# Linear-attention layers of a vision tower: query products on 64-row tiles, output products of two chunks on four 64x64 tiles, second norm in the same stage

**Trace summary.** The page is one execution under the profiler, slowest core; times in us unless marked ns, Lnnn a source line. Parts: engine busy times, 40 slices in busy tenths (PEclk is TensorE's granted clock), DMA queues, the critical chain, the costliest instruction groups (busy, mean ns, idle before and its releaser), DMA issues.

```text
span 862.3 us, 22006 instructions; the slowest of 8 cores (857.3 to 862.3 us)
## 1 busy us (share of the span) xinstructions
PE 779.7 (90%) x8959; PEld 457.5 (53%) x8959; DVE 481.7 (56%) x819; ACT 563.0 (65%) x1092; POOL 281.1 (33%) x273
## 2 busy tenths in 40 slices
PE   6979999889899997998999899998989996989994
PEld 3546676533576764455744664485358434543442
DVE  4566666536566674266755582657266656353431
ACT  1566776578576765766777668677767776356662
POOL 4044555303345553030600240052006000255663
PEclk9979999989699998999999999999999998799997
DMA  4070000000000000000000000000000000546762
GB/s 94 5 201 20 17 20 14 3 0 2 18 16 19 20 11 1 1 26 27 1 1 1 2 1 1 0 2 1 1 1 1 1 1 1 112 105 127 147 152 49
DMA packets 31914, 26.29 MB, mean 30 GB/s; under 512 B 19829, under 2 KB 30453, under 8 KB 31654
## 3 DMA queue, kind: packets, MB, share of 16 engines
q1 hardware_dynamic: 31422, 24.78, 12.8%
q10 hardware_dynamic: 392, 0.09, 0.1%
HBM read 20.08 MB, written 1.81 MB: 25 GB/s over the span
## 4 chain that ended last, share of the span: by engine, by line
PE 72%; ACT 14%; DVE 6%; issue 4%; POOL 1%; DMA 0%; POOLq 0%; ACTq 0%; DVEq 0%; SPq 0%
PE psum L234 9%; PE psum L395 8%; PE psum L386 8%; PE psum L764 6%; PE psum L1656 5%; PE psum L1665 4%; PE psum L1230 3%; ACT probT L859 3%; PE psum L1241 3%; ACT prob L866 3%; PE psum L1144 2%; PE psum L1219 2%; PE psum L789 2%; PE psum L1361 2%; PE psum L713 2%
## 5 line engine op out<-in xcount | busy, mean ns | idle before, releaser
L943 POOL TENSOR_TENSOR ssb<-ssb,smax 128x784 f32<-128x784 f32 x64 | 96.1, 1502 | 113.3 <-DVE smax L918 113.0
L234 PE MATMUL psum<-KS,spread 128*128 128x396 f32 (+1 forms) x240 | 102.0, 552 | 8.0 <-ACT KS L247 2.8
L253 ACT ACTIVATE rs<-psum,rows 128x396 f32<-128x396 f32 (+1 forms) x128 | 74.5, 589 | 52.7 <-PE psum L234 49.0
L859 ACT ACTIVATE probT<-psum 128x392 f32<-128x392 f32 x128 | 57.2, 496 | 51.4 <-PE psum L764 51.1
L1723 ACT ACTIVATE hid<-psum,mv 128x396 f32<-128x396 f32 x128 | 65.2, 591 | 34.0 <-PE psum L1656 34.0
L1321 POOL TENSOR_TENSOR qs<-raw,qm 99x512 f32<-99x512 f32 x16 | 17.2, 1077 | 205.2 <-DVE qm L1291 205.2
L386 PE MATMUL psum<-XN,w1p 64*128 64x396 f32 (+1 forms) x384 | 75.8, 520 | 5.8 <-ACT hid L415 3.5
L1744 DVE SCALAR_TENSOR_TENSOR pos<-psum,mv,KS 128x396 f32<-128x396 f32 x64 | 39.9, 629 | 68.7 <-PE psum L1665 59.6
L415 ACT ACTIVATE hid<-psum,lv 128x396 f32<-128x396 f32 x128 | 63.3, 609 | 21.8 <-PE psum L386 21.7
L234 PEld LDWEIGHTS psum<-KS,spread 128*128 128x128 f32 x240 | 45.2, 206 | 59.2 <-issue 18.7
L764 PE MATMUL psum<-ident,prob 113*128 113x113 f32 x512 | 66.8, 276 | 8.5 <-issue 3.8
(11 more groups left out here) (215 smaller groups left out, 1511.0 us busy)
## 6 DMA issues: line engine op xcount, KB each, us to landing
KS<-moe_weights SPq DMA_DIRECT2D x128, 99.0 KB, 3.4
Y<-qk SPq DMA_DIRECT2D x224, 12.2 KB
lw<-in_lin_w SPq DMA_DIRECT2D x4, 512.0 KB, 10.3
pos<-in_positions SPq DMA_DIRECT2D x1, 1584.0 KB, 10.9
out<-raw SPq DMA_DIRECT2D x14, 99.0 KB
tw<-in_tok_w SPq DMA_DIRECT2D x2, 512.0 KB, 5.7
rel<-in_rpb_rev SPq DMA_DIRECT2D x49, 3.1 KB, 2.5
mw<-in_moe_w SPq DMA_DIRECT2D x1, 520.0 KB
```

The lines of the kernel that those rows point to most:

```text
L234: pe.matmul(banks[var_banks[k % NV]][:, 0:width], spread[:, :], square_of(k), start=True, stop=True).then_inc(s_var, 1)
L253: act.activation(rs[:, (it * CH + k) % RS, 0:width], banks[var_banks[k % NV]][:, 0:width], ACT.Abs_reciprocal_sqrt, bias=eps).then_inc(s_r ...
L859: act.activation(probT[:, g % 2, m, :, :].rearrange("p j (c n) -> p (j c) n", c=2), banks[4 + m].rearrange("p (x n) -> p x n", n=C)[:, :, ...
L943: pool.tensor_tensor(ssb[:, i % 3, :, :], ssb[:, i % 3, :, :], smax[:, i % 3, :].unsqueeze(2).broadcast_to([P, U, WIN]), ALU.subtract).the ...
```

**Timings so far.**

| | before |
|---|---|
| median of 3 runs | 864.27 us (863.45 to 865.09) |
| profiled execution: its time | 864.11 us |
| profiled execution: span of the slowest core | 862.3 us (cores 857.3 to 862.3) |
| mean granted TensorE clock per core | 0.958 to 0.963 |
| TensorE busy / ScalarE / VectorE / GpSimd | 90% / 65% / 56% / 33% |
| chain that ended last: TensorE / ScalarE / VectorE | 72% / 14% / 6% |

**Reference program.**

```python
for l in range(L):                                   # L = 4
    h = _ln(x, g1[l], b1[l])
    q = (h @ Wq[l]).reshape(b, s, H, DH).transpose(0, 2, 1, 3)
    ...                                              # k, v the same way
    q = jax.nn.softmax(q, axis=-1) * scale           # over the 8 features of a head
    k = jax.nn.softmax(k, axis=-2)                   # over the tokens
    ctx = jnp.einsum('bhnd,bhne->bhde', k, v)
    attn = jnp.einsum('bhnd,bhde->bhne', q, ctx)
    attn = attn.transpose(0, 2, 1, 3).reshape(b, s, d)
    x = x + attn @ Wo[l] + bo[l]
    h = _ln(x, g2[l], b2[l])
    x = x + jax.nn.gelu(h @ W1[l] + bf1[l], approximate=False) @ W2[l] + bf2[l]
```

**Patch.** The query products of an image take one 64-row tile with 64 columns of weights; the products of two chunks are made in neighbouring steps and share banks 6 and 7, chunk parities crossed, and are copied out after the second. The output products of two chunks are four products on the four 64x64 tiles, and `mix` is kept as two 64-column halves. The second norm (variances, roots, scaling) is written into the stage of the output products, and `exponential` of the last chunk moves from `queries` to the end of `context`.

```diff
@@ -1090,21 +1090,21 @@
-            rk = sbl("rk", [P, 1])
+            rk = sbl("rk", [P, 2])
-            mix = sbl("mix", [P, P])
+            mix = sbl("mix", [P, 2, C])
-            qT = sbl("qT", [P, 2, CW])
+            qT = sbl("qT", [P, 4, CW])
-                "q", "qmax", "qev", "qsub", "qexp", "qsum", "qrcp", "qnrm", "qt", "qtev", "out", "res")}
+                "q", "qmax", "qev", "qsub", "qexp", "qsum", "qrcp", "qnrm", "qt", "qtev", "out", "res", "sqa", "sqd")}
@@ -1178,8 +1178,8 @@
             def chunk_at(i):
-                k, r = divmod(i - LAG, 2)
-                return k if r == 0 and 0 <= k < CH else None
+                j, e = divmod(i - LAG, 4)
+                return 2 * j + e if e < 2 and 0 <= j < CH // 2 else None
             def exponential(act, it, k):
                 act.wait_ge(sl["qsub"], it * CH + k + 1)
@@ -1221,14 +1221,20 @@
                             last.then_inc(sl["kv"], 1)
                         k = chunk_at(i)
                         if k is not None:
-                            if k >= 2:
-                                pe.wait_ge(sl["qev"], done(k - 2))
+                            e = k % 2
+                            if e:
+                                pe.wait_ge(sl["q"], done(k - 1))
+                            elif k:
+                                pe.wait_ge(sl["qev"], done(k - 1))
                             else:
-                                pe.wait_ge(sl["exp"], it * CH + 7 + k)
+                                pe.wait_ge(sl["exp"], it * CH + CH)
                             for n in range(TPC):
                                 a = k * CW + n * TT
-                                last = pe.matmul(banks[6 + k % 2][0:TT, n * P:(n + 1) * P], XN[:, a:a + TT],
-                                                 lw[:, it, LW["q"]:LW["q"] + P], start=True, stop=True)
+                                for h in range(2):
+                                    r, o = slice(h * C, (h + 1) * C), (e * TPC + n) * C
+                                    last = pe.matmul(banks[6 + (h ^ e)][0:TT, o:o + C], XN[r, a:a + TT],
+                                                     lw[r, it, LW["q"] + h * C:LW["q"] + (h + 1) * C],
+                                                     start=True, stop=True)
                             last.then_inc(sl["q"], 1)
                         g = i - LAG
                         if g >= 0:
@@ -1252,17 +1258,21 @@
                             act.wait_ge(sl["ctx"], it * NQ + i - 3)
                             act.activation(kv_of(i), banks[i % 4][0:TT, :], ACT.Copy).then_inc(sl["kvev_act"], 1)
                         k = chunk_at(i)
-                        if k is not None:
+                        if k is not None and k % 2:
                             act.wait_ge(sl["q"], done(k))
                             if k >= 2:
                                 act.wait_ge(sl["qsub"], done(k - 2))
-                            act.activation(raw_queries(k), banks[6 + k % 2][0:TT, :], ACT.Copy).then_inc(sl["qev"], 1)
+                            for e in range(2):
+                                act.activation(raw[:, :, :].rearrange("p e (n s c) -> p (e n) s c", n=TPC, s=2)[:, :, e, :],
+                                               banks[6 + e][0:TT, :].rearrange("p (n c) -> p n c", c=C),
+                                               ACT.Copy).then_inc(sl["qev"], 1)
                         k = chunk_at(i - 2)
                         if k is not None and k < CH - 2:
                             exponential(act, it, k)
                     act.wait_ge(sl["ctx"], it * NQ + NQ)
                     act.activation(gram[:, :], banks[4][:, 0:C], ACT.Copy).then_inc(sl["gram"], 1)
                     exponential(act, it, CH - 2)
+                    exponential(act, it, CH - 1)
                 @block.vector
                 def _(dve):
@@ -1281,11 +1291,14 @@
                     dve.wait_ge(sl["exp"], it * CH + CH)
                     dve.tensor_reduce(ksum1[:, :], ksum[:, :], op=ALU.add, axis=AX.X).then_inc(sl["sum"], 1)
                     dve.wait_ge(sl["sum"], it + 1)
-                    dve.reciprocal(rk[:, :], ksum1[:, :]).then_inc(sl["rk"], 1)
+                    for h in range(2):
+                        for o in range(2):
+                            dve.reciprocal(rk[o * C:(o + 1) * C, h:h + 1], ksum1[h * C:(h + 1) * C, :])\
+                                .then_inc(sl["rk"], 1)
                     for i in range(NQ + LAG):
                         k = chunk_at(i)
                         if k is not None:
-                            dve.wait_ge(sl["qev"], done(k))
+                            dve.wait_ge(sl["qev"], it * CH + k // 2 * 2 + 2)
                             if k >= 2:
                                 dve.wait_ge(sl["qsub"], done(k - 2))
                             dve.tensor_reduce(qm[:, k % 2, :], raw_queries(k).rearrange("p (g d) -> p g d", d=HD),
@@ -1301,10 +1314,11 @@
                     for h in range(2):
                         r = slice(h * C, (h + 1) * C)
                         dve.tensor_tensor(ctm[r, r], banks[5][r, P:P + C], bdmask[r, r], ALU.mult).then_inc(sl["mask"], 1)
-                    dve.wait_ge(sl["rk"], it + 1)
+                    dve.wait_ge(sl["rk"], 4 * (it + 1))
                     dve.wait_ge(sl["mix"], it + 1)
-                    dve.tensor_scalar(mix[:, :], banks[5][:, 0:P], rk[:, :], QSCALE, ALU.mult, ALU.mult)\
-                        .then_inc(sl["mixev"], 1)
+                    for h in range(2):
+                        dve.tensor_scalar(mix[:, h, :], banks[5 - h][:, 0:C], rk[:, h:h + 1], QSCALE, ALU.mult, ALU.mult)\
+                            .then_inc(sl["mixev"], 1)
                     for k in (CH - 2, CH - 1):
                         normaliser(k)
@@ -1326,65 +1340,154 @@
                     for k in (CH - 2, CH - 1):
                         normalised_probs(k)
-            def queries(block, it):
+            def queries_and_norm(block, it, norms):
+                PAIRS_Q = CH // 2
                 def done(k):
                     return it * CH + k + 1
+                def normed(k):
+                    return norms * CH + k + 1
+                def turned_queries(k):
+                    return qT[:, k % 4, :]
+                def out_bank(k):
+                    return banks[(2 if k % 4 < 2 else 4) + k % 2]
+                def square_of(k):
+                    return KS[:, k * CW:(k + 1) * CW]
                 @block.tensor
                 def _(pe):
-                    for i in range(CH + 2):
-                        if i < CH:
-                            pe.wait_ge(sl["qnrm"], done(i))
-                            if i >= 2:
-                                pe.wait_ge(sl["qtev"], done(i - 2))
+                    def turns(j):
+                        for k in (2 * j, 2 * j + 1):
+                            pe.wait_ge(sl["qnrm"], done(k))
+                            if j:
+                                pe.wait_ge(sl["qtev"], done(k - 2))
                             for n in range(TPC):
-                                last = pe.transpose(banks[i % 2][:, n * TT:(n + 1) * TT],
-                                                    probs(i)[:, n * P:(n + 1) * P], ident[0:TT, 0:TT])
+                                last = pe.transpose(banks[k % 2][:, n * TT:(n + 1) * TT],
+                                                    probs(k)[:, n * P:(n + 1) * P], ident[0:TT, 0:TT])
                             last.then_inc(sl["qt"], 1)
-                        if i == 0:
-                            pe.wait_ge(sl["gram"], it + 1)
-                            pe.matmul(banks[5][:, P:P + C], lw[:, it, LW["v"]:LW["v"] + P], gram[:, :], start=True, stop=True)\
-                                .then_inc(sl["heads"], 1)
-                        if i == 1:
-                            pe.wait_ge(sl["mask"], 2 * it + 2)
-                            pe.matmul(banks[5][:, 0:P], ctm[:, :], lw[:, it, LW["o"]:LW["o"] + P], start=True, stop=True)\
-                                .then_inc(sl["mix"], 1)
-                        k = i - 2
-                        if k >= 0:
-                            pe.wait_ge(sl["qtev"], done(k))
-                            if k >= 2:
-                                pe.wait_ge(sl["res"], done(k - 2))
-                            if k == 0:
-                                pe.wait_ge(sl["mixev"], it + 1)
-                            pe.matmul(banks[2 + k % 2][:, 0:CW], mix[:, :], qT[:, k % 2, :],
-                                      start=True, stop=True).then_inc(sl["out"], 1)
+                    def outs(j):
+                        pe.wait_ge(sl["qtev"], done(2 * j + 1))
+                        if j == 0:
+                            pe.wait_ge(sl["mixev"], 2 * it + 2)
+                        if j >= 2:
+                            pe.wait_ge(sl["res"], done(2 * j - 3))
+                        for e in range(2):
```

(113 more changed lines are left out.)

**Outcome.** New time over old: 1.073, so slower.

| | before | after |
|---|---|---|
| median | 864.27 us (863.45 to 866.07) | 928.62 us (926.58 to 942.39) |
| ratio after / before | | 1.073, 95% interval 1.071 to 1.074 |
| span of the slowest core, profiled execution | 862.3 us | 926.8 us |
| granted TensorE clock, mean per core | 0.958 to 0.963 | 0.881 to 0.918 |

What follows compares the result with a forecast made beforehand. The prediction took ScalarE's order to bind: 3.8 us in `context` plus 4.7 in the tail, 8.5 us per layer, 34 for four, shaved to 31 for overlapping hand-offs, giving 895 us, 8 in 10 between 878 and 908.

Steps and rivals of the forecast that it cites:

- The step that failed: Whole layer: TensorE ends most waits before the change, but ScalarE's rewritten order binds after it; no size given.
- ScalarE's order in the stage of the context products: In `context`: copying two chunks together exposes GpSimd's latency before the exponentials, ending the last copy 3.8 us later per layer.
- The tail: From the last copy to gelu: late `mix` and fixed-order norm rounds put first gelu at 23.0 us, before 18.3: 4.7 lost.
- the 22 us that merging the norm was to bring at best: Layer tails: if ScalarE's waits fall into slack, 5.5 us of variances leave each, giving 842 us; chance of faster 0.07.
- the gain of nothing: Query products in `context`: less TensorE work there gains nothing on its own.

**Why the prediction missed.**

The direction was right and the size was not: 895 us were forecast (878 to 908), 928.6 measured.

**The main cause of the outcome is TensorE's clock.** The query products, split into twice as many of 64 columns, hold the granted clock at 0.50 through the stage of the context products in 20 of 32 layers, once it has fallen there. The stage then takes 44.5 us instead of 32.2; with the tail (from there to gelu), such a layer costs 11.9 us more than one left alone. With three such layers of four that is 36 us of the 64. Putting the old 128-column products back in the changed kernel gave 898.7 us (30 us back); the split products alone, in the kernel of before, gave 926.4 us.

**The step that failed** is the first: "TensorE ends most waits before the change, but the change rewrites the order on ScalarE, and I expect that order to bind", with "Less TensorE work there gains nothing on its own". It took TensorE's speed as fixed and put a cost of the tiles at nothing, and asked only what ScalarE's order would do. In a layer with the clock down, TensorE is busy 34.00 of 34 us and binds again, with ScalarE idle over half of the time. Before the change every core had kept clock 1.00 there, so no row of the page warned of it; a question to ask was what shorter products would do in a stage that TensorE filled (20.23 of 20.30 us).

**ScalarE's order in the stage of the context products: mechanism right, size too large.** The paired copies were said to expose GpSimd's latency there and cost 3.8 us a layer. At full clock the stage went from 30.2 to 32.2 us: 2.0. The waits were there (1.41 and 0.95 us ahead of the exponentials). The pairing is what costs it: with the tiles alone, unpaired, the stage took 30.2 us at full clock, and paired but with the old products 32.5. The pairs came 5.7, 6.6 and 6.1 us apart, where 6.2, 7 and 7 were forecast. A likely reason is that each copy was charged 0.60 us, its duration, while copies in a row start 0.5 us apart. (One sum in that step, 1.9 + 2 x 1.07, is 4.04 and not 4.05, which changes nothing.)

**The tail: the path right, the number partly luck.** In the layers whose context stage kept its clock, `mix` (the weights of the output products) was ready 7.7 us after the last copy of queries (7.3 forecast), the first residual began after 10.1 (9.8) and the first gelu after 23.6 to 24.1 in eleven of twelve (23.0). The tail was said to lose 4.7 us a layer and lost 5.5 or more (17.0 to 22.5). But TensorE's clock fell to 0.50 in every one of these tails (mean 0.72 to 0.78), which the forecast had put at nothing; how long this tail takes at full clock no run shows. With the old context stage and the new tail the kernel took 879.7 us: the merged tail does cost by itself, but there too the clock fell in all 32 tails. With the last two exponentials moved behind the first two copies of the turned queries it took 872.2 us. Of these 7.5 us, about 1 us a layer, 4 in all, is the order at a like clock (tails of 18.7 against 19.9 us at a mean of 0.91); the rest is that the clock now stayed up in 14 tails. That the long wait for `mix` lets the clock fall fits these two runs but was not tested by itself. Of the 22 us that merging the norm was to bring at best, nothing was left: even in those 14 tails it took 17.5 us, against 17.0.

**The tiles' own gain.** At full clock a chunk took 0.85 us where it had taken 0.97, 1.0 us a layer. With the tiles alone the stage stayed at 30.2 us even at full clock, its first products starting 0.5 us later; so the gain of nothing was right, and only the cost of nothing was wrong. The Trainium skill, TensorEngine Tiling (Array Packing), section Theoretical Speedup, gives "Up to 2×" for a dimension of 64 or less. By that row 0.97 us would become 0.49 at best, an estimate; the trace has 0.85. With the same split over all 128 rows a chunk needed 1.46 us at full clock and 2.75 at half, where the tiles needed 0.85 and 1.52. The tiles gained 1.7x to 1.8x on the split, and the split had cost 1.5x.

**What starts the fall is not settled.** Restoring the shorter pause ahead of the first query products (1.04 us instead of 1.58) left 19 of 32 layers with the clock down, against 20, and 928.7 us. With the old products and the new order the clock still fell in six layers, but was back within 4 us. With the old products, the old order and the shorter pause it fell in none. So the split is needed for the long stretch, but the tiles with the shorter pause and no pairing were not run; which layers fall differs between cores that do the same work, and no run here tells why.

**What to carry to other kernels.**

Before splitting products in a stage that TensorE bounds, ask what the split does to its clock as well as to its work: look at the granted clock of the stage, not only at busy time, since a TensorE at half clock looks 100% busy. Compare layers and cores that do the same work within one trace, and read the clock of every stage of the ones that look unharmed: here they had lost it in the tail. Compare like with like: a chunk's time from start to start is not the step that a chain of waits shows (0.97 against 0.87 us for the same products). Where stages are merged, write down for each engine which instruction stands behind which wait: two exponentials ahead of a copy were worth 7.5 us, about half of it by way of the clock.

**What the runs showed of the hardware.**

A clock of 0.50 lasted 44 us (about 406 to 450 us on core 0) although TensorE was busy all through the first 34 of them. In the kernel with the tiles alone, the same instructions held 0.50 for 32 us in one layer of a core and 1.00 for 18 us in another. The Trainium skill, TensorE: Matmul & The Clock Gate, section What's actually happening, says that "the default state is throttled, and activity releases the throttle". The trace agrees in that with products of 128 columns the clock was back within 4 us, TensorE being busy all the time; it shows too that instructions back to back, with no idle time between them, need not release it.

The clock also fell behind waits: in one tail of the changed kernel TensorE was busy 0.62 of 2 us at clock 1.00, then 0.91 of 2 us while it fell, and idle for the next 2 us at 0.50. In the kernel of 872.2 us it stayed at 1.00 in 14 tails of 32 and fell in the other 18, with the same instructions.

At half clock a chunk of tiled query products took 1.52 us against 0.85, a factor of 1.8; the 128-column products took 1.84 (in the changed kernel with them put back) against 0.97.
